# Late tiles of the second expert loop in a new order, and five of eight sequences combined and stored within the loop

### What is the reference?

```python
def ffn(x):
    scores = x @ Wr + br
    top 2 of 8 experts per token; weights = softmax over the two scores
    for i in range(8):
        y = relu(x @ W1[i] + b1[i]) @ W2[i] + b2[i]
        out += y * weights[..., i:i + 1]
x = x + 0.5 * ffn(layernorm(x))
x = x + attention(layernorm(x))
x = x + 0.5 * ffn(layernorm(x))
```

### What does the change do?

- The list of the late 30 tiles has three groups of 8 experts in place of two. First come the full tiles (as before), then the tiles of each expert that were open, partly filled, when six sequences were counted, then those begun later. Before, the last two were one group, by expert.
- So the pairs of the first six sequences all lie in the first 55 tiles (`ALL_OF_EARLY`). When those are scattered, SyncE loads the rows of sequences 0, 4, 1, 2, 3, 5, one with each of its tile loads 63 to 68.
- VectorE combines sequences 0 to 3 in rounds 61 to 68, half a sequence a round; GpSimd combines sequence 4 in four operations, ahead of its scatters 62, 64, 66 and 68.
- Their stores are issued behind the last tile's load. Behind the last scatter the rows of sequences 6 and 7 are loaded; sequences 5, 6 and 7 are combined by VectorE after the loop.
- The rows of a sequence come in one transfer in place of two, and have room for all sequences, in the memory of `qx` and at the end of `xn`.

```diff
-SEGS = 2 * E
+SEGS = 3 * E
+ALL_OF_EARLY = EARLY_BATCHES * BT * TOPK + E - 1
+BY_POOL = 4
+BY_DVE = (0, 1, 2, 3)
+LAST = (5, 6, 7)
+FIRST_COMBINE = 61
...
-        last_rows = xn[:].rearrange("p (s j t) d -> p s j t d", s=SEQS, t=BT)
+        last_rows = qx[:].rearrange("p g j n -> p (g j n)").bitcast(F32).rearrange("p (b j t d) -> p b j t d", b=NB, j=TOPK, t=BT)
+        pool_rows = xn[:].rearrange("p t d -> p (t d)")[:, (TT - TOPK * BT) * D:TT * D].rearrange("p (j t d) -> p j t d", j=TOPK, t=BT)
...
+            def combine_last(b, m):
+
+                seq = x[:, BT * b:BT * b + BT, :]
+                if m < TOPK:
+                    if m == 0:
+                        pool.wait_ge(last_rows_in[b], 16)
+                        pool.wait_ge(mixed2, 1)
+                    nc.gpsimd.tensor_tensor(pool_rows[:, m], pool_rows[:, m], weight[:, m, BT * b:BT * b + BT].unsqueeze(2).to_broadcast([P, BT, D]),
+                                            ALU.mult).then_inc(seq_weighted[m], 1)
+                elif m == TOPK:
+                    pool.wait_ge(seq_weighted[0], NB)
+                    nc.gpsimd.tensor_tensor(seq, seq, pool_rows[:, 0], ALU.add).then_inc(seq_first, 1)
+                else:
+                    pool.wait_ge(seq_weighted[1], NB)
+                    pool.wait_ge(seq_first, NB)
+                    nc.gpsimd.tensor_tensor(seq, seq, pool_rows[:, 1], ALU.add).then_inc(seq_combined, 1)
...
+                if m in (62, 64, 66, 68):
+                    combine_last(BY_POOL, m // 2 - 31)
                 pool.wait_ge(y_sb, done(NT + m))
...
+                    if n == FIRST_COMBINE + 2:
+                        scattered(ALL_OF_EARLY)
+                    if FIRST_COMBINE + 2 <= n < FIRST_COMBINE + 2 + EARLY_BATCHES:
+                        load_results((0, BY_POOL, 1, 2, 3, 5)[n - FIRST_COMBINE - 2])
                     row = sp.value_load(first_row[0:1, n:n + 1], min_val=0, max_val=E * REGION)
                     sp.dma_start(xs2[:, k, :], x_slots[bass.ds(row, P), :]).then_inc(xs2_in[k], 16)
 
-            def scattered():
+            def scattered(tiles):
 
                 for k in range(DEEP):
-                    sp.wait_ge(y_out[k], 16 * uses(k, DEEP))
-
-            def load_results(b, room, loaded):
-
-                for j in range(TOPK):
-                    sp.dma_start(room[:, j].rearrange("p t d -> p (t d)"), y_rows_v[b, :, :, j, :].rearrange("p t d -> p (t d)")).then_inc(loaded, 16)
+                    sp.wait_ge(y_out[k], 16 * ((tiles + DEEP - 1 - k) // DEEP))
+
+            def load_results(b):
+
+                room = pool_rows if b == BY_POOL else last_rows[:, b]
+                sp.dma_start(room.rearrange("p j t d -> p j (t d)"), y_rows_v[b]).then_inc(last_rows_in[b % EARLY_BATCHES], 16)
+
+            def store_out(b):
+
+                sp.dma_start(out_v[:, b].rearrange("p t d -> p (t d)"), x[:, BT * b:BT * b + BT, :].rearrange("p t d -> p (t d)")).then_inc(stored, 16)
...
-            scattered()
-            for b in range(SEQS):
-                load_results(b, last_rows[:, b], last_rows_in[b])
-            for b in range(NB):
-                sp.wait_ge(combined, b + 1)
-                sp.dma_start(out_v[:, b].rearrange("p t d -> p (t d)"), x[:, BT * b:BT * b + BT, :].rearrange("p t d -> p (t d)")).then_inc(stored, 16)
-                if b + SEQS < NB:
-                    load_results(b + SEQS, last_rows[:, b], last_rows_in[b])
+            for i, b in enumerate(BY_DVE):
+                sp.wait_ge(combined, i + 1)
+                store_out(b)
+            sp.wait_ge(seq_combined, NB + 1)
+            store_out(BY_POOL)
+            scattered(NT)
+            load_results(6)
+            load_results(7)
+            for i, b in enumerate(LAST):
+                sp.wait_ge(combined, len(BY_DVE) + i + 1)
+                store_out(b)
             sp.wait_ge(stored, 16 * NB)
...
                 step(nc.vector.tensor_scalar(den2[:], gap2[:], 1.0, None, ALU.add))
                 step(nc.vector.reciprocal(den2[:], den2[:]))
                 step(nc.vector.tensor_scalar(weight[:, 0, :], den2[:], 0.5, None, ALU.mult))
-                step(nc.vector.tensor_tensor(weight[:, 1, :], weight[:, 0, :], gap2[:], ALU.mult))
+                nc.vector.tensor_tensor(weight[:, 1, :], weight[:, 0, :], gap2[:], ALU.mult).then_inc(mixed2, 1)
+                dve.wait_ge(mixed2, 1)
...
                 dve.wait_ge(rank_sb, NB if late else EARLY_BATCHES)
-                nc.vector.tensor_copy(counts_i[:], rank[:, BT, :]).then_inc(lists_sb, 1)
+                nc.vector.tensor_copy(counts_i[:, late, :], rank[:, BT, :]).then_inc(lists_sb, 1)
                 dve.wait_ge(lists_sb, late + 1)
                 segs = SEGS if late else E
                 lo, hi = (EARLY_TILES, NT) if late else (0, EARLY_TILES)
                 span = [P, hi - lo, segs]
                 ends2 = seg_ends[:, 0:segs]
                 if late:
-                    step(nc.vector.tensor_scalar(counts_i[:], counts_i[:], P - 1, None, ALU.add))
-                step(nc.vector.tensor_scalar(full_i[:, late, :], counts_i[:], P.bit_length() - 1, None, ALU.logical_shift_right))
-                step(nc.vector.tensor_copy(lens[:, late * E:late * E + E], full_i[:, late, :]))
-                if late:
-                    nc.vector.tensor_tensor(starts[:, E:SEGS], starts[:, 0:E], lens[:, 0:E], ALU.add)
-                    step(nc.vector.tensor_tensor(lens[:, E:SEGS], lens[:, E:SEGS], lens[:, 0:E], ALU.subtract))
+                    step(nc.vector.tensor_scalar(tiles_i2[:], counts_i[:], P - 1, None, ALU.add))
+                    step(nc.vector.tensor_scalar(tiles_i2[:], tiles_i2[:], P.bit_length() - 1, None, ALU.logical_shift_right))
+                    step(nc.vector.tensor_copy(tiles_f2[:], tiles_i2[:]))
+                    nc.vector.tensor_tensor(starts[:, E:2 * E], starts[:, 0:E], lens[:, 0:E], ALU.add)
+                    nc.vector.tensor_tensor(starts[:, 2 * E:SEGS], starts[:, 0:E], tiles_f2[:, 0, :], ALU.add)
+                    nc.vector.tensor_tensor(lens[:, E:2 * E], tiles_f2[:, 0, :], lens[:, 0:E], ALU.subtract)
+                    step(nc.vector.tensor_tensor(lens[:, 2 * E:SEGS], tiles_f2[:, 1, :], tiles_f2[:, 0, :], ALU.subtract))
+                else:
+                    step(nc.vector.tensor_scalar(full_i[:], counts_i[:, 0, :], P.bit_length() - 1, None, ALU.logical_shift_right))
+                    step(nc.vector.tensor_copy(lens[:, 0:E], full_i[:]))
...
-            def combine():
-
-                for b in range(NB):
-                    at = b % SEQS
-                    dve.wait_ge(last_rows_in[at], 16 * TOPK * (b // SEQS + 1))
-                    for j in range(TOPK):
-                        for t in range(BT * b, BT * b + BT):
-                            last = nc.vector.scalar_tensor_tensor(x[:, t, :], last_rows[:, at, j, t % BT, :], weight[:, j, t:t + 1],
-                                                                  x[:, t, :], ALU.mult, ALU.add)
-                        if j == 0:
-                            step(last)
+            def combine_last(b, j):
+
+                if j == 0:
+                    dve.wait_ge(last_rows_in[b % EARLY_BATCHES], 16 * (b // EARLY_BATCHES + 1))
+                for t in range(BT * b, BT * b + BT):
+                    last = nc.vector.scalar_tensor_tensor(x[:, t, :], last_rows[:, b, j, t % BT, :], weight[:, j, t:t + 1],
+                                                          x[:, t, :], ALU.mult, ALU.add)
+                if j == 0:
+                    step(last)
+                else:
                     last.then_inc(combined, 1)
...
                 result2(n)
-            combine()
+                if FIRST_COMBINE <= n < FIRST_COMBINE + TOPK * len(BY_DVE):
+                    combine_last(BY_DVE[(n - FIRST_COMBINE) // TOPK], (n - FIRST_COMBINE) % TOPK)
+            for b in LAST:
+                for j in range(TOPK):
+                    combine_last(b, j)
```

More of the change, by code:

```diff
@@ L61 @@
 HT = TT // HALVES
-SEQS = 4
 PARTS = 4 * HD
@@ L250, in build @@
         dest = sb("dest", [P, TOPK, BT], I32)
-        counts_i = sb("counts_i", [P, E], I32)
-        full_i = sb("full_i", [P, 2, E], I32)
+        counts_i = sb("counts_i", [P, 2, E], I32)
+        full_i = sb("full_i", [P, E], I32)
+        tiles_i2 = sb("tiles_i2", [P, 2, E], I32)
+        tiles_f2 = sb("tiles_f2", [P, 2, E])
         lens = sb("lens", [P, SEGS])
@@ L382, in build @@
         slot_copied = sem("slot_copied")
-        last_rows_in = [sem(f"last_rows_in{i}") for i in range(SEQS)]
+        last_rows_in = [sem(f"last_rows_in{b}") for b in range(EARLY_BATCHES)]
         seq_weighted = [sem(f"seq_weighted{j}") for j in range(TOPK)]
@@ L386, in build @@
         combined = sem("combined")
+        mixed2 = sem("mixed2")
         seq_stats = sem("seq_stats")
@@ L408, in build @@
         xn_rows_v = xn_rows.rearrange("(t p) d -> p t d", p=P)
```

(2 more changed lines are left out.)

### What did one profiled run look like?

One profiled execution on the slowest core, in us unless ns is written; L12 is line 12 of the kernel. 1 busy time (PEld: TensorE's weight loads), 2 busy tenths in 40 slices (PEclk: granted clock), 3 DMA queues, 4 the chain that ended last, 5 costly groups with the idle time before them and its releaser, 6 DMA issues.

```text
span 866.9 us, 19668 instructions
## 1 busy us (share of the span) xinstructions
PE 772.5 (89%) x5042; PEld 537.5 (62%) x5042; DVE 638.7 (74%) x1906; ACT 537.3 (62%) x1161; POOL 430.3 (50%) x577
## 2 busy tenths in 40 slices
PE   3455998799999999999999999999999899989970
PEld 1115997699954555555555555555555399989970
DVE  6794565378778789788888898888888365766648
ACT  2284776466556666776766667767667766656740
POOL 4086565854255443574655644531514157775540
PEclk9756999899999999999999999999999999989995
DMA  8983222821146353271553632624521222222227
GB/s 329 285 206 92 78 84 59 232 64 48 48 150 168 102 180 107 75 233 56 174 149 90 193 114 88 197 61 161 140 84 62 79 62 80 82 82 75 73 71 269
DMA packets 104987, 107.90 MB, mean 124 GB/s; under 512 B 10018, under 2 KB 85154, under 8 KB 102786
## 3 DMA queue, kind: packets, MB, share of 16 engines
q1 hardware_dynamic: 96258, 88.59, 34.4%
q0 software_dynamic: 8640, 18.24, 7.0%
HBM read 42.29 MB, written 53.94 MB: 111 GB/s over the span
## 4 chain that ended last, share of the span: by engine, by line
PE 78%; DVE 10%; issue 4%; DMA 3%; ACT 3%; POOL 1%; SPq 0%; DVEq 0%; ACTq 0%; POOLq 0%
PE psum L1274 15%; PE psum L1286 14%; PE psum L1265 13%; PE psum L1177 7%; PE psum L1190 7%; PE psum L1148 7%; PE psum L1159 6%; DVE x L1703 2%; PE psum L1222 2%; DVE neg_max L1777 1%; ACT tile_row L1040 1%; PE psum L1168 1%; PE psum L1139 1%; DMA xs<-xn_rows,token 1%; ACT tile_row L1038 1%
## 5 line engine op out<-in xcount | busy, mean ns | idle before, releaser
L1777 DVE TENSOR_REDUCE neg_max<-psum 128x1 f32<-128x512 f32 x512 | 331.3, 684 | 54.6 <-PE psum L1265 53.0
L988 ACT ACTIVATE xn<-psum 128x512 f32<-128x512 f32 x512 | 276.1, 596 | 118.6 <-PE psum L1274 116.5
L1274 PE MATMUL psum<-qx,kx 128*128 128x512 f32 x512 | 227.1, 448 | 1.4 <-ACT xn L988 0.9
L1265 PE MATMUL psum<-kx,qx 128*128 128x512 f32 x512 | 207.4, 405 | 7.7 <-DMA qx<-qx 4.9
L1274 PEld LDWEIGHTS psum<-qx,kx 128*128 128x128 f32 x512 | 95.6, 188 | 131.0 <-ACT xn L988 108.5
L1286 PE MATMUL psum<-xn,vx 128*32 128x512 f32 x1024 | 136.4, 605 | 0.7 <-ACT xn L988 0.7
L1265 PEld LDWEIGHTS psum<-kx,qx 128*128 128x128 f32 x512 | 96.9, 189 | 31.1 <-DVE neg_max L1777 12.3
L741 POOL DMA_INDIRECT y_rows<-ys,row_to x71 | 68.9, 971 | 53.7 <-DVE ys L1694 41.8
L699 POOL DMA_INDIRECT xs<-xn_rows,token x71 | 67.7, 954 | 37.5 <-PE psum L1139 18.4
L1159 PE MATMUL psum<-w_all,hT 128*128 x568 | 79.3, 284 | 1.0 <-issue 0.7
L1148 PE MATMUL psum<-xsT,w_up 128*128 128x128 f32 x568 | 78.8, 284 | 0.0
(11 more groups left out here) (229 smaller groups left out, 941.9 us busy)
## 6 DMA issues: line engine op xcount, KB each, us to landing
x_slots<-unfilled SPq DMA_DIRECT2D x32, 576.0 KB
qk_rows<-q_parts SPq DMA_DIRECT2D x16, 512.0 KB
qk_rows<-k_parts SPq DMA_DIRECT2D x16, 512.0 KB, 4.0
qx<-qk_rows SPq DMA_DIRECT2D x32, 256.0 KB
kx<-qk_rows SPq DMA_DIRECT2D x32, 256.0 KB
rows<-x_slots SPq DMA_DIRECT2D x71, 72.0 KB
w_all<-in_experts SPq DMA_DIRECT2D x8, 578.0 KB, 11.5
y_slots<-ys SPq DMA_DIRECT2D x71, 64.0 KB
```

Source lines behind the costliest of these rows:

```text
L988: nc.scalar.activation(probs[:, c % 2, j, :], ps_st[place], ACT.Exp, scale=HD ** -0.5).then_inc(exp_sb, 1)
L1265: nc.tensor.matmul(bank, qx[:, g, j, c * P:(c + 1) * P], kx[:, g, j, :], start=True, stop=True).then_inc(s_ps, 1)
L1274: nc.tensor.matmul(ps_st[place], kx[:, g, j, c * P:(c + 1) * P], qx[:, g, j, :], start=True, stop=True).then_inc(st_ps, 1)
L1777: nc.vector.tensor_reduce(neg_max[:, g % 2, j, c:c + 1], bank, AX.X, ALU.max, negate=True).then_inc(s_max, 1)
```

### How long did it take before?

| | us |
|---|---|
| three runs | 872.55, 868.62, 870.09; median 870.09 |
| the profiled execution's own time | 868.66 |
| its span in the trace | 866.9 |
| its mean granted TensorE clock | 0.948 |
| TensorE busy | 772.5 (89%) |
| VectorE busy | 638.7 (74%) |
| ScalarE busy | 537.3 (62%) |
| GpSimd busy | 430.3 (50%) |
| one tile late in the second loop, in the chain of waits | 0.11 turn, 0.89 up, 0.89 down: 1.89 |
| one operation of `combine` (L1703), 128x128, mean of 64 | 0.347 |
| one scatter of a tile (L741) on GpSimd, mean of 71 | 0.971 |
| GpSimd, an elementwise operation of 128x512 (L602), mean of 2 | 1.052 |

### Did it help?

New time over old: 0.9949, so faster.

The median is 864.88 us (862.13 to 867.62, five runs) against 869.16 us (868.61 to 872.55, five runs): a ratio of 0.9949, 95% interval 0.9929 to 0.9969. The same kernel, run again with the experiments, took 863.00 us against 869.32 us, a ratio of 0.9939 (0.9920 to 0.9958). The change makes the kernel faster by 0.5 to 0.6%, 4.3 to 6.3 us.

What follows compares the result with a forecast made beforehand. TensorE was taken to pace the late loop at 1.89 us a tile, VectorE where it combines, then transfers and VectorE the end. Minus 13.2, plus 2.5, 1.3 and 0.3 made about minus 9: 861.0 us, range 856 to 865.5.

Steps and rivals of the forecast that it cites:

- The end, minus 13.2 us: Behind the last scatter: only sequences 6 and 7 stay behind the wait, 4.4 us instead of 17.6, minus 13.2 us.
- VectorE's share of the combining makes the loop slower by 2.5 us: Late in the second expert loop: VectorE needs 2.2 us a tile against TensorE's 1.89, 2.5 us in all over eight tiles.
- GpSimd has room for its four operations, at no cost: Late in the loop: four operations of about 1.05 us mostly fit GpSimd's room over a scatter of 0.97 us a tile.
- The late lists, plus 1.3 us, and 0.3 for a longer low clock: Where TensorE waits for the late lists: larger and added VectorE operations cost 1.3 us, longer low clock 0.3 us.
- the term for the clock: Added to the cost of the late lists: plus 0.3 us for longer low clock.
- The way to slower, a low clock through the last tiles: Last ten tiles: TensorE's pauses lower its clock, some 3.6 us a tile, 17 us lost, 875 us; held unlikely, slower 0.04.
- The loads of rows: Late in the loop: rows of sequences 0 to 5 load once 55 tiles are scattered; no cost in the sum.

### Why was the prediction right on the direction and too high on the gain?

The prediction was 861.0 us, some 9 us faster; measured were 864.88 and 863.00 us in two comparisons, 4.3 and 6.3 us faster, and 6.3 to 7.0 us in the traces, from the start of the late lists to the end. The main cause of the gain: of eight sequences that VectorE combined behind the wait for the last rows, six are combined before it, which shortens the end of the kernel, from the result of the last tile on, from 27.19 to 13.7 us. What took half of that back: in the last nine rounds of the loop, of one tile each, GpSimd's four elementwise operations hold up VectorE just where VectorE's own combining has made it the engine that sets the pace; those rounds take 22.6 us instead of 16.2.

- *The end, minus 13.2 us.* The prediction left two of eight sequences behind the wait for the last rows. Right: minus 13.4 to 13.5. The combining behind the wait fell from 17.89 to 4.54 us, the wait itself (6.11 against 6.16 us) and the last store (2.5 against 2.4 us) did not change, and sequence 5, with 2.31 us, fitted into the wait.
- *VectorE's share of the combining makes the loop slower by 2.5 us.* Right in kind, a little too high: with VectorE's combining alone in the loop the nine rounds took 18.14 us, 1.96 more than before, with 2.03 to 2.17 us for a round of combining against the 2.2 of the estimate.
- *GpSimd has room for its four operations, at no cost.* This is the step that failed. The prediction asked whether GpSimd had the time, and it had: with GpSimd's combining alone in the loop the nine rounds took 16.18 us, as before, and the kernel 860.14 us. It did not ask what those operations do to VectorE. An operation of VectorE that reads both inputs from SBUF, the memory that the engines share, stands until GpSimd's operation has ended: the operation that works out the target rows of a tile took 0.62 to 1.18 us in place of 0.15, four times, and ended within 0.04 us of it. VectorE's half of the relu, which reads from PSUM, the memory that TensorE writes, kept its 0.61 us for two beside the same GpSimd operation. With VectorE at its limit, such holds go on to TensorE. With sequence 4 given to VectorE behind the loop, the four long rounds of 3.71, 2.68, 3.94 and 2.90 us fell to about 2.16 each, together by 4.6 us, the nine rounds by 4.45, and the kernel took 859.67 us. The Trainium skill, page "SBUF — State Buffer", section "Who interferes with whom", has the rule: a VectorE instruction with two SBUF inputs contends with a GpSimd instruction that reads SBUF, one with at most one such input, outside the modes that use both ports for one input, does not. The traces agree on both halves, by the 1.10 and the 0.61 us. The section "SBUF: two separate sides" of the same page says that whichever of the two starts first has the shared ports for its whole instruction, and the other blocks; here the holds of 1.55 and 1.79 us were longer than GpSimd's operation (1.05 and 1.27), and the VectorE operation with the second hold began, in the timeline, 0.6 us ahead of it, during the scatter before. The measured price is the higher one and decides. Why is not settled; GpSimd's spans are rough in these traces, so that its recorded starts may be off.
- *The late lists, plus 1.3 us, and 0.3 for a longer low clock.* The operations grew as estimated (0.66 to 0.90 us, TensorE's stop 4.11 to 5.33 us), but the price was too high, and the term for the clock had the wrong sign. With the new order of the tiles alone 0.4 us were left at tile 61. The kernel's time, 869.62 us against 869.32, a ratio of 1.0006 (0.9993 to 1.0019), agrees but would not exclude the price forecast. The full clock was back 11.9 us after the lists began in the kernel before and 11.6 with the new order alone, though TensorE stood 1.22 us longer in between; so TensorE worked at a clock of 0.50 for 4.6 us behind the stop instead of 6.2. The longer stop replaced low clock that was paid before.
- *The way to slower, a low clock through the last tiles.* It did not come: in the stretch with the pauses the granted clock stayed at 1.00 with TensorE busy for only 3.49 and 3.01 of 4 us.
- *The loads of rows.* The prediction gave them no price. Right: with the six early loads and all combining behind the loop, the nine rounds took 16.18 us, and the kernel 863.35 us.

The sum, by stretches: minus 13.4 to 13.5 at the end, plus 1.96 and plus 4.45 in the nine rounds, and plus 0.05 to 0.65 behind the lists is minus 6.3 to minus 7.0 us, against 6.3 us in the second comparison and 4.3 in the first, whose interval reaches from 2.7 to 6.2. That the first trace shows a span only 1.0 us shorter than before is a matter of what lies ahead of the change: its lists began at 761.42 us, those of the six other traces between 755.08 and 756.82.

### What carries over to other kernels?

When work goes to an engine with time to spare, price what it does to its neighbour too: here a GpSimd elementwise operation stopped VectorE operations with two SBUF inputs, harmless where VectorE had room (0 us for four operations) and paid almost in full where it had none (4.45 us for four operations of 4.65 us together). Fill a wait for transfers with work that is ready before packing that work into a full loop: loading early and combining behind the loop gave 6 us at no cost in the loop, and a sequence that had cost 4.45 us in the loop cost nothing in the wait. Read a small change from the stretches it touches, as what lay ahead of them moved by up to 6 us between traces.

### What did the hardware show that was not expected?

- Holds longer than the recorded operation that causes them: four combining operations 2.68 us for 1.13, the target rows 1.94 us for 0.15, beside GpSimd operations of 1.05 and 1.27 us that directly followed a scatter. Beside a scatter alone the target rows kept 0.15 us: with all combining behind the loop, one of these operations ran at 836.05 us within a scatter from 835.63 to 836.60.
- Scatters on GpSimd took 1.07 to 1.13 us beside VectorE's combining, and 0.96 to 0.97 in the rounds ahead of it.
- A longer stop of TensorE need not cost its length: 1.22 us more of stop left 0.05 to 0.66 us over six traces, as the full clock came back at about the same time from the start of the lists, and TensorE worked less at the low one.
